# The first layer's sum over block 0 made between the pair products, kept in SBUF and added by VectorE at the end

### What is the reference?

```python
e = jnp.stack([tbl_0[ids[:, 0]], tbl_1[ids[:, 1]], ...], axis=1)      # 512 x 32 x 64
p, q = e[:, row_idx, :], e[:, col_idx, :]                             # all pairs i < j
z = jnp.einsum('bpe,fpe,bpf->bp', p, kernel, q)                       # 512 x 496
h = jnp.concatenate([z, dense_ctx], axis=1)                           # 512 x 512
h = jnp.maximum(h @ W_top1 + b_top1, 0.0)                             # 512 x 512
h = jnp.maximum(h @ W_top2 + b_top2, 0.0)                             # 512 x 256
y = h @ W_top3                                                        # 512 x 1
```

### What was edited?

The sum of the first layer over block 0 is made at four places ("h" in `WORK`) between the pair products, one output tile at each, into the PSUM bank `t_ps`; ScalarE copies each to SBUF (`h1_early`, in space of pair weights that are used up). At the end TensorE sums blocks 1, 3 and 2 only, VectorE adds the early part of each tile, and ScalarE's activation reads that sum from SBUF. The turning of block 3 ("t") comes one step earlier, and its copy lies in the same order on ScalarE. The order of the pair steps stays as it was.

```diff
-WORK = ("012rrr34r5rrrrrrrr6rrrrrrr7rrrrrrr8ssrsrrsr9rsrrsrrsrArsrsrrBsrrsrrsrrCsrrsrrsrrDsrrsrrEsrsrrrsgF"
-        "sggsrgrsgrsrgsgrsrgsrgrsgrsgrsgrsgrsgsgrrrrrrrr")
+WORK = ("012rrr34r5rrrrrrrr6rrrrrrr7rrrrrrr8ssrsrrsr9rsrrsrrsrArsrsrrBsrrsrrsrrCsrrsrrsrrDsrrsrrEsrsrrrsgFs"
+        "ggsrgrsghrsrgsghrsrgsrhgrsgrshgrsgrsgrsgsgrtrrrrrrr")
+EARLY_BLOCKS = (0,)
...
-TURN_Z_AT = NSTEPS - 6
-READY_BLOCKS = tuple(g for g in range(BLOCKS) if g != ROW_BLOCKS - 1)
+READY_BLOCKS = tuple(g for g in range(BLOCKS) if g != ROW_BLOCKS - 1 and g not in EARLY_BLOCKS)
+
+THROUGH_T = sorted([(g, "early", n) for n, g in enumerate(EARLY_SUMS)] + [(TURN_Z_AT, "turn", 0)])
+THROUGH_T = [item[1:] for item in THROUGH_T]
...
+    ACT_ORDER += [("early", n) for n, g in enumerate(EARLY_SUMS) if g == _g]
+    if _g == TURN_Z_AT:
+        ACT_ORDER.append(("turn", 0))
...
+        h1_early = k_sb[:, 0:2, :].rearrange("p q (h b) -> p (q h) b", b=BATCH)
+        h1_both = k_sb[:, 2:4, :].rearrange("p q (h b) -> p (q h) b", b=BATCH)
...
                 else:
-                    reduce(i)
-            act.wait_ge(z_rows_made, 1)
-            nc.scalar.activation(z_t[:, ROW_BLOCKS, :], t_ps[:, :], COPY).then_inc(z_rows_copied, 1)
+                    act.wait_ge(t_made, THROUGH_T.index((kind, i)) + 1)
+                    to = h1_early[:, i, :] if kind == "early" else z_t[:, ROW_BLOCKS, :]
+                    nc.scalar.activation(to, t_ps[:, :], COPY).then_inc(t_copied, 1)
             act.wait_ge(weights_in, 16 * (2 * BLOCKS + 3))
             for n in range(H1T):
-                act.wait_ge(h1_sum, n + 1)
-                nc.scalar.activation(h1_t[:, n, :], bil[:, n // 2, n % 2, :], RELU,
+                act.wait_ge(h1_added, n + 1)
+                nc.scalar.activation(h1_t[:, n, :], h1_both[:, n, :], RELU,
                                      bias=b1_sb[:, n:n + 1]).then_inc(h1_ready, 1)
...
             finish_block(ROW_BLOCKS - 1)
+            for n in range(H1T):
+                dve.wait_ge(h1_sum, n + 1)
+                nc.vector.tensor_tensor(h1_both[:, n, :], bil[:, n // 2, n % 2, :], h1_early[:, n, :],
+                                        ADD).then_inc(h1_added, 1)
...
+            def early_sum(n):
+
+                wait_t("early", n)
+                pe.wait_ge(weights_in, 16 * (2 * BLOCKS + 3))
+                pe.wait_ge(z_copied, max(EARLY_BLOCKS) + 1)
+                for g in EARLY_BLOCKS:
+                    last = nc.tensor.matmul(t_ps[:, :], w1_sb[:, g, n * P:(n + 1) * P], z_t[:, g, :],
+                                            start=(g == EARLY_BLOCKS[0]), stop=(g == EARLY_BLOCKS[-1]))
+                last.then_inc(t_made, 1)
```

More of the change, by code:

```diff
@@ L57 @@
 UNIT_NUMBER = {unit: u for u, unit in enumerate(UNITS)}
-STEPS, ARRIVALS, BY_POOL = [], {}, []
+STEPS, ARRIVALS, BY_POOL, EARLY_SUMS = [], {}, [], []
 _rows, _units = iter(ROW_STEPS), iter(UNIT_STEPS)
@@ L65 @@
         BY_POOL.append(_kind == "g")
+    elif _kind == "t":
+        TURN_Z_AT = len(STEPS)
+    elif _kind == "h":
+        EARLY_SUMS.append(len(STEPS))
     else:
@@ L218, in build @@
         units_added = sem("units_added")
-        z_rows_made = sem("z_rows_made")
-        z_rows_copied = sem("z_rows_copied")
+        t_made = sem("t_made")
+        t_copied = sem("t_copied")
+        h1_added = sem("h1_added")
         summed = sem("summed")
@@ L336, in _ @@
                     copy_x(i)
-                else:
-                    reduce(i)
-            act.wait_ge(z_rows_made, 1)
-            nc.scalar.activation(z_t[:, ROW_BLOCKS, :], t_ps[:, :], COPY).then_inc(z_rows_copied, 1)
+                elif kind == "reduce":
+                    reduce(i)
+                else:
+                    act.wait_ge(t_made, THROUGH_T.index((kind, i)) + 1)
+                    to = h1_early[:, i, :] if kind == "early" else z_t[:, ROW_BLOCKS, :]
+                    nc.scalar.activation(to, t_ps[:, :], COPY).then_inc(t_copied, 1)
             act.wait_ge(weights_in, 16 * (2 * BLOCKS + 3))
             for n in range(H1T):
-                act.wait_ge(h1_sum, n + 1)
-                nc.scalar.activation(h1_t[:, n, :], bil[:, n // 2, n % 2, :], RELU,
+                act.wait_ge(h1_added, n + 1)
+                nc.scalar.activation(h1_t[:, n, :], h1_both[:, n, :], RELU,
                                      bias=b1_sb[:, n:n + 1]).then_inc(h1_ready, 1)
@@ L523, in wait_reduced, with wait_t @@
                     pe.wait_ge(reduced[1], sum(BY_POOL[:count]))
+            def wait_t(kind, n):
+                wait_x(COUPLES - 1)
+                if THROUGH_T.index((kind, n)):
+                    pe.wait_ge(t_copied, THROUGH_T.index((kind, n)))
+            def early_sum(n):
[6 more added lines that the diff above has]
+                last.then_inc(t_made, 1)
             weights_waited = set()
@@ L530, in _ @@
                     arrive(c)
+                for n, at in enumerate(EARLY_SUMS):
+                    if at == g:
+                        early_sum(n)
                 if g == TURN_Z_AT:
                     wait_reduced(BLOCK_UNITS * BTILES)
-                    wait_x(COUPLES - 1)
+                    wait_t("turn", 0)
                     for b in range(BTILES):
                         last = nc.tensor.transpose(t_ps[:, b * P:(b + 1) * P], z_turned[1][:, b, :], ident[:, :])
-                    last.then_inc(z_rows_made, 1)
+                    last.then_inc(t_made, 1)
                 contract(g)
@@ L544, in sum_ready_blocks @@
                     nc.tensor.matmul(bil[:, n // 2, n % 2, :], w1_sb[:, g, n * P:(n + 1) * P], z_t[:, g, :],
-                                     start=(g == 0), stop=False)
+                                     start=(g == READY_BLOCKS[0]), stop=False)
             pe.wait_ge(weights_in, 16 * (2 * BLOCKS + 3))
             pe.wait_ge(z_copied, ROW_BLOCKS - 1)
-            pe.wait_ge(z_rows_copied, 1)
+            pe.wait_ge(t_copied, len(THROUGH_T))
             pe.wait_ge(prod_done, len(ROW_STEPS) - 1)
```

### Where does the old version spend its time?

The page is one execution under the profiler, slowest core; times in us unless marked ns, Lnnn a source line. Parts: engine busy times, 40 slices in busy tenths (PEclk is TensorE's granted clock), DMA queues, the critical chain, the costliest instruction groups (busy, mean ns, idle before and its releaser), DMA issues.

```text
span 236.0 us, 3846 instructions
## 1 busy us (share of the span) xinstructions
PE 216.8 (92%) x1056; PEld 76.1 (32%) x1056; DVE 172.1 (73%) x168; ACT 137.1 (58%) x1073; POOL 150.9 (64%) x200
## 2 busy tenths in 40 slices
PE   0498898989997989989999999999999899999995
PEld 0133333323333333323333332322323233334441
DVE  0967751877876897898899889899898989841000
ACT  0201202001100899999999999999999999600122
POOL 3777777777777777777777720388988988600000
PEclk9999999999999999999999999999999999999999
DMA  6999414999211111111111100000000000000000
GB/s 204 324 314 358 139 31 136 351 363 359 45 24 28 29 27 26 29 27 27 28 28 27 27 18 0 1 4 0 1 0 0 4 1 1 0 3 0 0 0 0
DMA packets 9177, 17.62 MB, mean 75 GB/s; under 512 B 2770, under 2 KB 3414, under 8 KB 9156
## 3 DMA queue, kind: packets, MB, share of 16 engines
q1 hardware_dynamic: 4904, 12.43, 15.5%
q0 software_dynamic: 3328, 3.41, 6.7%
q10 hardware_dynamic: 924, 1.54, 2.1%
HBM read 17.37 MB, written 0.00 MB: 74 GB/s over the span
## 4 chain that ended last, share of the span: by engine, by line
PE 68%; POOL 14%; issue 8%; DVE 4%; DMA 4%; ACT 0%; DVEq 0%
PE bil L497 25%; PE bil L486 17%; PE z_ps L512 14%; POOL x_rows L246 14%; PE bil L544 4%; PE bil L573 3%; DMA x_rows<-tbl_dram,ids_sb 3%; DVE prod L393 2%; PE t_ps L452 2%; PE bil L566 1%; DMA ids_sb<-ids_dram 1%; DVE turned L383 1%; DVE x_t L398 1%; PE z_ps L559 0%; ACT prod L348 0%
## 5 line engine op out<-in xcount | busy, mean ns | idle before, releaser
L330 ACT ACTIVATE turned<-turned 128x64 f32<-128x64 f32 x528 | 125.9, 239 | 14.3 <-DVE turned L383 14.3
L246 POOL DMA_INDIRECT x_rows<-tbl_dram,ids_sb x104 | 102.1, 982 | 34.0 <-issue 31.4
L393 DVE TENSOR_TENSOR prod<-bil,x_t 128x1024 f32<-128x1024 f32 x80 | 94.2, 1214 | 19.6 <-PE bil L497 19.6
L330 ACT ACTIVATION_READ_ACCUMULATOR turned<-turned 128x1 f32 x528 | 98.1, 186 | 0.0
L497 PE MATMUL bil<-x_t,k_sb 64*128 64x512 f32 x320 | 81.4, 614 | 1.3 <-DVE prod L393 1.2
L383 DVE TENSOR_TENSOR turned<-bil,x_rows 128x1024 f32<-128x1024 f32 x48 | 57.0, 1215 | 6.7 <-PE bil L486 6.6
L261 POOL TENSOR_TENSOR turned<-turned 128x512 f32<-128x512 f32 (+4 forms) x75 | 45.5, 607 | 18.0 <-DVE turned L383 13.3
L486 PE MATMUL bil<-k_sb,x_t 64*128 64x512 f32 x192 | 50.3, 619 | 2.4 <-DVE x_t L398 2.4
L497 PEld LDWEIGHTS bil<-x_t,k_sb 64*128 64x128 f32 x320 | 27.6, 185 | 46.9 <-issue 19.7
L512 PE MATMUL z_ps<-prod,pick 128*32 128x512 f32 x320 | 38.5, 598 | 0.0
L319 ACT ACTIVATE x_t<-t_ps 128x512 f32<-128x512 f32 x8 | 4.8, 598 | 50.7 <-PE t_ps L441 27.8
(11 more groups left out here) (28 smaller groups left out, 30.9 us busy)
## 6 DMA issues: line engine op xcount, KB each, us to landing
k_sb<-kpairs_dram SPq DMA_DIRECT2D x16, 512.0 KB, 11.9
x_rows<-tbl_dram,ids_sb POOLq DMA_INDIRECT x104, 2.4
late<-ids_hot_dram SPq DMA_DIRECT2D x3, 512.0 KB, 7.2
late<-tbl_dram ACTq DMA_DIRECT2D x6, 224.0 KB
late<-w_dram SPq DMA_DIRECT2D x4, 256.0 KB
late<-dense_rows_dram SPq DMA_DIRECT2D x3, 256.0 KB, 5.2
w_sb<-w_dram SPq DMA_DIRECT2D x4, 128.0 KB
late<-tbl_dram ACTq DMA_DIRECT2D x6, 26.0 KB
```

What stands on the lines that cost most here:

```text
L246: nc.gpsimd.indirect_dma_start(x_rows[:, c, n, half * EMB:(half + 1) * EMB], None, tables[2 * k + half], bass.IndirectOffsetOnAxis(ap=ids_ ...
L330: last = nc.scalar.activation(products, products, COPY, accum_out=z_turned[block - ROW_BLOCKS + 1][:, b, row:row + 1])
L393: nc.vector.tensor_tensor(prod[:, k % PROD_SLOTS, :, :], bil[:, g % BIL_SLOTS, :, :], x, MULT).then_inc(prod_done, 1)
```

### How fast was the old version?

| what | value |
|---|---|
| time, median of 3 runs (lowest to highest) | 237.88 us (236.68 to 238.33) |
| the profiled execution: its time, its span | 237.81 us, 236.0 us |
| granted TensorE clock, mean | 1.00 of full |
| busy: TensorE, VectorE, ScalarE, GpSimd | 216.8, 172.1, 137.1, 150.9 us |
| last pair-product matmuls and last group sum ahead of the first layer | up to 208.6 us |
| ScalarE's last reduction ends | about 204 us |

### Did it help?

Faster: a run takes 0.86% less time than it did.

The changed kernel takes 235.75 us (median of 12 runs, 234.59 to 236.52) against 237.99 us for the kernel before beside it (12 runs): a ratio of 0.9914 with a 95% interval of 0.9898 to 0.9931, so 0.86% less. That is 2.05 us; the two medians differ by 2.24 us. The prediction was 235.4 us, with a range of 233.8 to 237.4.

A forecast was written before the change was run, and what follows sets the result against it. The prediction took TensorE alone to set the end, with room for the moved matmuls among the pair products. Its terms: 237.88 - 3.5 (end) + 0.8 (early sums) + 0.2 (copies) = 235.4 us, range 233.8 to 237.4.

The forecast's parts named there:

- The saving at the end: First-layer matmuls at the end: without block 0, 8 of 24 instructions leave TensorE's path, 3.5 us less.
- The early sums: Block 0's sums moved among the pair products: product slots absorb most except next to group sums; 0.2 us each, 0.8 us.
- ScalarE's copies: Four more copies of 0.6 us in slices where ScalarE is never idle; VectorE hardly waits for its reductions; 0.2 us added.
- The feared case: ScalarE's four copies and waits at the shared PSUM bank exceed the saving: 240.3 us; slower by over 1% had chance 0.08.
- The additions on VectorE: New additions at the end, about 0.68 us each; first sum through addition and activation before TensorE finishes all four; cost 0.

### Why was the prediction right, and where it was not?

The kernel became 0.86% faster (237.99 to 235.75 us; by the ratio of 0.9914, 2.05 us), because 3.43 us of first-layer matmuls left the end, where TensorE alone sets the time, and the same work between the pair products gave back only 1.75 us. With the early sums over block 0 and their copies left out altogether the kernel took 234.26 us, 3.8 us less than before. The end's 3.43 us and 0.23 us of the earlier turning of block 3 account for that, so nothing else of size is in the change.

- **The saving at the end: right.** The forecast took 8 of 24 matmul instructions, 3.5 us. The two groups went from 5.35 + 5.15 us to 3.63 + 3.44 us, 3.43 us less.
- **The early sums: right in kind, the term mis-sized.** The forecast said that the three product slots absorb most of each sum except next to group sums, and put back 0.8 us for four. It was 1.75 us: the stretch from VectorE's last copy of features to the end took 59.34 us with them and 57.59 us without. Two numbers were off. A sum holds TensorE 1.06 us, not 0.9, and the steps between it and the next group sum win back little: 0.4 us of the first early sum, three steps ahead of a group sum, still showed behind that group sum (VectorE idle 1.15 instead of 0.75 us), and 0.67 us behind the next one, which has an early sum two steps ahead. The early sum three steps behind a group sum brought a further stop of 0.34 us. Together these are 1.41 of the 1.75 us; the rest lies in shorter gaps.
- **Position is the cause of that price.** With three of the same sums moved to one step ahead of group sums, and the fourth four steps behind one, VectorE idled 1.69 us behind each of those three and the kernel took 237.85 us, a ratio of 1.0011 to the kernel before: no gain. With three sums in all, each at least five steps ahead of the next group sum and six steps or more behind the one before it or behind an arrival, VectorE idled 0.75 us behind each group sum and nowhere else, and the 234.32 us are those of the kernel without early sums. Room ahead of the next group sum is not enough: with three sums at such steps and the fourth one step behind the arrival of the last couple of features, VectorE idled 0.75 us behind each group sum but 1.16 us behind that fourth sum. The kernel took 235.28 us, which can't be told from the changed kernel. There TensorE had first waited 0.55 us for VectorE's copy out of the bank that the sum needs.
- **ScalarE's copies: forecast at 0.2 us, they cost nothing in this kernel.** With the early sums kept and the copies taken out it took 236.04 us, and the stretch was the same 59.34 us. There is little room, though: with the copies alone VectorE waited 0.41 us for ScalarE near the last unit step. The feared case, ScalarE as the real pace (240.3 us), did not come.
- **The additions on VectorE: right, nothing.** The first starts at 221.18 us, the first activation at 221.96 us, and TensorE goes on at 223.71 us without a gap.
- **Missed: turning block 3 one step earlier.** The forecast had no term for it. It gave 0.23 us: VectorE's last stop fell from 0.99 to 0.75 us.

By the trace, -3.43 + 1.75 - 0.23 = -1.91 us; the ratio of the times says -2.05 us, and the forecast -2.5 us. The total is nearer than its terms, and that part is luck: the early sums cost 0.95 us more than their term, and 0.43 us of it were made up by the copies' 0.2 us, which were not needed, and the turning's 0.23 us, which was not in the sum. The chances had "faster by over 1%" and "within 1%" nearly even; the measured 0.86%, interval 0.7 to 1.0%, is the second.

The profile's busy share would have misled here: from 150 to 208 us TensorE is shown busy for 57.27 of 58 us before and 57.50 after, and yet had room for three sums. The Trainium skill, "Perfetto Trace Analysis", section "Identifying the Most-Contended Engine", says that matmul busy share is no good measure of how near a kernel is to the roofline. With that the trace agrees: the three sums at good steps lengthened the stretch by 0.09 us. What shows the room is the pace, 0.86 us a step on TensorE where it runs freely against 1.13 us on VectorE.

### What carries over to other kernels?

Work taken off a serial end and put into a stretch that another engine paces is not made free by the average slack of the engine that does it: it costs what the moved piece takes out of the lead at that very step. Count the steps on both sides, those since the last hold-up (a group sum, an arrival) and those to the next one, and read the price off the pacing engine's idle brackets. Where the result leaves by a shared bank that a backlogged engine empties, the pieces must also stand further apart than that backlog.

### What did the runs show of the hardware that was not expected?

- A float32 product of 128x128 by 128x512 takes 0.86 us among its like (3.43 us for four at the end) but 1.06 us from its start to the next matmul's where it stands between pair products of 64-row tiles (159.51 to 160.57 us). The first step behind it took 0.96 instead of 0.86 us. Whether the change of tile shape is the cause was not tested.
- ScalarE came to the copy of the first early sum 6 us after the sum had begun in the changed kernel (the sum at 159.5 us, the copy at 165.5 us), and 7.5 us after it with the sums close ahead of the group sums. It cost nothing as long as nobody asked for the bank: without the copies the changed kernel's stretch was the same 59.34 us.
- Where TensorE came to a group sum with its lead regained, VectorE's idle time behind it was 0.75 us each time from 148 us on, in every kernel, and never less. Earlier there is one shorter stop, of 0.52 us (at 124.48 us in the kernel before). The Trainium skill, "Perfetto Trace Analysis", section "Optimization Strategy", reads the same gap coming again and again on the engine that should be full as a possible lack of SBUF or PSUM buffers for the next tile. No run here had more than three product slots, so this stays open.
